# Graph network on one core: lane numbers and exponents read from PSUM, four banks for all sums

## The edit

The lane numbers are copied to bank 7 of PSUM at the start of every pass but the max pass, and the one-hot reads them there. ScalarE writes the exponents that the messages read to bank 5 of PSUM, in one buffer instead of two in SBUF. The plain and relate passes use four banks for their sums instead of eight.

```diff
--- before.py
+++ after.py
@@ -45,7 +45,7 @@
 SC_TURNS = EC // SC_U
 STAGE_TURNS = (SC_TURNS - SC_TURNS // 2, SC_TURNS // 2)
 assert SC_TURNS * SC_U == EC and SC_TURNS % 2 == 1
-BANKS = {"max": 8, "plain": 8, "relate": 8, "attend": 4}
+BANKS = {"max": 8, "plain": 4, "relate": 4, "attend": 4}
 PRIME = U
 BIG = 2.0 ** 100
 LN_EPS = 1e-5
@@ -191,7 +191,6 @@
         lane = sb("lane", [P, 1])
         parts_a = sb("parts_a", [P, 3, B * H], BF16)
         OHK = sb("OHK", [P, 3, U * B], BF16)
-        EX = sb("EX", [P, 2, U * H])
         exs = sb("exs", [P, B * H])
         st1 = sb("st1", [P, B])
         st2 = sb("st2", [P, B])
@@ -295,6 +294,8 @@
         RT_ps = psf[:, 512:512 * 4].bitcast(BF16)[:, 0:SC_U * P].rearrange("p (c n) -> p c n", n=P)
         T_ps = psf[:, 4 * 512:5 * 512].bitcast(BF16)
         EDM_ps = ps[:, 6, 0:U * 2 * H]
+        iota_ps = ps[:, 7, 0:P]
+        EX = ps[:, 5, 0:U * H]
         XT_ps = psf[:, 0:NB * D]
         Y_ps = psf[:, 3 * 512:3 * 512 + NB * D]
 
@@ -918,7 +919,7 @@
                     if ahead:
 
                         act.wait_ge(s_msg, i * (2 * PU) + (att * PAIRS + (ahead - 1) * PU))
-                    nc.scalar.activation(EX[:, g, :], SC[:, :], ACT.Exp).then_inc(s_ex, 1)
+                    nc.scalar.activation(EX, SC[:, :], ACT.Exp).then_inc(s_ex, 1)
 
                     nc.scalar.activation(M[:, g * U:(g + 1) * U, D:D + H], SC[:, :].rearrange("p (u h) -> p u h", h=H),
                                          ACT.Exp).then_inc(s_den, 1)
@@ -1315,7 +1316,7 @@
 
                     local = dloc[:, bass.ds((i * 2 + ahead) * (U * 4), U * 4)].rearrange("p (u f) -> p u f", f=4)[:, :, 1:2]
                     v.tensor_tensor((NE if kind == "max" else OH)[:, g * U:(g + 1) * U, :],
-                                    iota_n[:, :].unsqueeze(1).to_broadcast([P, U, P]), local.to_broadcast([P, U, P]),
+                                    (iota_n[:, :] if kind == "max" else iota_ps).unsqueeze(1).to_broadcast([P, U, P]), local.to_broadcast([P, U, P]),
                                     ALU.not_equal if kind == "max" else ALU.is_equal).then_inc(s_oh, 1)
 
                 def stage_targets(blocks, i, ahead, tiles=range(U)):
@@ -1380,7 +1381,7 @@
                         dve.wait_ge(rel_landed[g], i * 16 + 16)
                         ins = v.tensor_tensor(M[:, s, 0:D + 1], M[:, s, 0:D + 1], G[:, s, :], ALU.mult)
                     else:
-                        weight = EX[:, g, :].rearrange("p (u h) -> p u h", h=H)[:, 2 * q:2 * q + 2, 0:heads]
+                        weight = EX.rearrange("p (u h) -> p u h", h=H)[:, 2 * q:2 * q + 2, 0:heads]
                         c = D // heads
                         ins = v.tensor_tensor(M[:, s, 0:D].rearrange("p u (h c) -> p u h c", h=heads),
                                               G[:, s, 0:D].rearrange("p u (h c) -> p u h c", h=heads),
@@ -1450,6 +1451,8 @@
                             if kind == "relate" and k in (1, 3):
                                 message(i, g, k // 2 + 2)
 
+                if kind != "max":
+                    L(v.tensor_copy(iota_ps, iota_n[:, :]))
                 one_hot(0, 0, 0)
                 if kind == "attend":
                     stage_targets(load_blocks(dve, o, 0, U), 0, 0)
```

## What the kernel has to compute

```python
# layer 0: attention, one head
v = leaky_relu(a1[row] + a2[col], 0.01)
m = segment_max(v, row)
ev = exp(v - m[row])
out = segment_sum((ev / segment_sum(ev, row)[row])[:, None] * h[col], row)
# layer 1: three times
agg = segment_sum((h @ W)[row] * norm[:, None], col) + b
# layer 2: three times, four heads of 64
e = leaky_relu(e_src[src] + e_dst[dst], 0.2)
ex = exp(e - segment_max(e, dst)[dst])
out = segment_sum(h[src] * (ex / (segment_sum(ex, dst)[dst] + 1e-16))[:, :, None], dst) + b
# layer 3
m = clifford_linear(h[src] * rel[etype], msg_w, msg_b) * gate * norm
h_agg = segment_sum(m, dst)
```

## The kernel as it stood

| | |
|---|---|
| median of 3 executions | 8145.31 us (8137.32 to 8147.84) |
| profiled execution | 8168.15 us, span 8166.4 us |
| VectorE busy | 5399.1 us (66%) |
| GpSimd busy | 5228.1 us (64%) |
| TensorE busy, matmul | 4767.1 us (58%) |
| ScalarE busy | 938.3 us (11%) |
| chain that ended last | GpSimd 44%, issue 23%, VectorE 15%, DMA 10%, TensorE 7% |
| mean granted TensorE clock | 0.697 |

### Profiler output for the unedited kernel

How to read it: one execution, slowest core, us unless ns; L and a number is a source line. 1 busy time by engine, 2 the same in 40 slices (tenths; PEclk the granted TensorE clock), 3 DMA queues, 4 the chain that set the end, 5 groups by cost and what they waited for, 6 DMA issues and landing times.

```text
span 8166.4 us, 104107 instructions
## 1 busy us (share of the span) xinstructions
PE 4767.1 (58%) x26022; PEld 3299.8 (40%) x26022; DVE 5399.1 (66%) x12661; ACT 938.3 (11%) x1655; POOL 5228.1 (64%) x4886
## 2 busy tenths in 40 slices
PE   0364555557755774765677456774566456663664
PEld 0354224444434442443344344444444344442343
DVE  7866984347773445445444787778878697776666
ACT  0010000002221001000000102220122102220001
POOL 3887307777776776777777707773377607764771
PEclk9856985557766666565665667776777668776667
DMA  1000000013345335334433633335233623335662
GB/s 43 2 2 2 5 21 2 2 19 98 98 107 136 102 101 132 101 102 107 128 102 101 142 106 89 98 97 145 72 98 98 134 79 98 98 80 146 196 194 65
DMA packets 408119, 723.88 MB, mean 89 GB/s; under 512 B 108974, under 2 KB 259959, under 8 KB 408055
## 3 DMA queue, kind: packets, MB, share of 16 engines
q0 software_dynamic: 217760, 522.02, 26.0%
q1 hardware_dynamic: 190295, 201.12, 7.9%
HBM read 632.57 MB, written 89.75 MB: 88 GB/s over the span
## 4 chain that ended last, share of the span: by engine, by line
POOL 44%; issue 23%; DVE 15%; DMA 10%; PE 7%; DVEq 1%; ACT 0%; POOLq 0%; ACTq 0%; SPq 0%
POOL G L516 40%; POOL early L532 4%; DMA early<-relation_table,rec_dst 3%; DMA relation_rows<-early 2%; DMA G<-node_table,rows 2%; DVE G L1537 2%; PE ps L786 1%; DVE HY L1160 1%; DVE HY L1162 1%; PE ps L588 1%; DVE HY L1159 1%; PE ps L730 1%; DVE HY L1529 1%; DMA G<-score_table,rows 1%; DVE OHK L1526 1%
## 5 line engine op out<-in xcount | busy, mean ns | idle before, releaser
L516 POOL DMA_INDIRECT G<-node_table,rows x3080 | 3127.7, 1015 | 1608.8 <-issue 911.8
L789 PE MATMUL ps<-HY,OHA 128*128 128x264 f32 (+1 forms) x4400 | 1725.8, 540 | 1019.1 <-DVE HY L1385 670.7
L1400 DVE TENSOR_TENSOR acc<-acc,ps 128x256 f32 (+2 forms) x3520 | 1488.0, 423 | 1205.3 <-PE ps L786 1035.5
L789 PEld LDWEIGHTS ps<-HY,OHA 128*128 128x128 f32 x4400 | 1050.7, 260 | 1503.8 <-DVE HY L1385 874.4
L786 PE MATMUL ps<-G,OHA 128*128 128x256 f32 x2640 | 1229.1, 615 | 619.9 <-DMA G<-node_table,rows 587.3
L786 PEld LDWEIGHTS ps<-G,OHA 128*128 128x128 f32 x2640 | 719.0, 301 | 1129.0 <-DVE acc L1400 654.4
L1385 DVE TENSOR_TENSOR HY<-G,EX 128x512 f32<-128x512 f32 x880 | 608.0, 691 | 436.2 <-DMA G<-node_table,rows 407.9
L516 POOL DMA_INDIRECT G<-score_table,rows x440 | 439.1, 998 | 445.3 <-ACT rows L906 323.7
L495 POOL DMA_INDIRECT records_src<-stage,idx x425 | 613.1, 1443 | 143.8 <-issue 121.9
L532 POOL DMA_INDIRECT early<-relation_table,rec_dst x440 | 569.5, 1294 | 211.7 <-DMA relation_rows<-early 108.3
L516 POOL DMA_INDIRECT G<-node_table_scaled,rows x440 | 457.7, 1040 | 245.5 <-issue 131.3
(11 more groups left out here) (391 smaller groups left out, 6270.1 us busy)
## 6 DMA issues: line engine op xcount, KB each, us to landing
relation_rows<-early SPq DMA_DIRECT2D x440, 128.5 KB, 3.8
HY<-relation_rows SPq DMA_DIRECT2D x55, 1028.0 KB, 6.2
G<-node_table,rows POOLq DMA_INDIRECT x3080, 2.8
OHA<-source_low_rows SPq DMA_DIRECT2D x165, 256.0 KB, 3.2
node_table<-HY SPq DMA_DIRECT2D x7, 3200.0 KB, 14.2
G<-score_table,rows POOLq DMA_INDIRECT x440, 2.3
early<-relation_table,rec_dst POOLq DMA_INDIRECT x440, 4.4
G<-node_table_scaled,rows POOLq DMA_INDIRECT x440, 2.8
```

What stands on the lines that cost most here:

```text
L516: pool.indirect_dma_start(out=d_(k), out_offset=None, in_=t_, in_offset=bass.IndirectOffsetOnAxis(ap=rows[:, k, c_:c_ + 1], axis=0)).then_ ...
L789: last = nc.tensor.matmul(ps[:, bank, 0:w], OH[:, s, :], M[:, s, 0:w], start=True, stop=True)
L1400: ins = v.tensor_tensor(part, part, ps[:, k % BANKS[kind], 0:w], ALU.add)
```

## Measured

The kernel now needs 2.9% less time.

| | before | after |
|---|---|---|
| median | 8145.21 us (8137.32 to 8147.84) | 7907.87 us (7896.18 to 7909.34) |
| span of the profiled execution | 8166.4 us | 7906.2 us |
| GpSimd busy | 5228.1 us | 4985.0 us |
| VectorE busy | 5399.1 us | 5396.4 us |

The ratio is 0.9707, with a 95% interval of 0.969 to 0.9724: the change saves 237 us.

The account below looks back on a forecast made before the run. GpSimd's gather issues, 1.25 us apart, were taken to set the pace of the sum passes. Stretching of 216 + 42 = 258 us, less 20, gave 238: 8145 - 238 = 7907 us, between 7870 and 8020.

Parts of the forecast that it names:

- That the issues pace the passes: Sum passes: GpSimd's gather issues follow each other in 1.25 us, 0.95 work and 0.30 gap, and VectorE's messages wait.
- The sum: Gather issues: stretching of 216 us on 3080 issues plus 42 on 440, less 20, saves 238 us.
- The 20: Estimated 20 us taken off the gain for relate messages that still block and for new collisions.
- What blocks: two inputs in SBUF: Gather issues: a VectorE instruction with both inputs in SBUF, running when an issue begins, stretches it; one example 0.67 us.
- The step that failed: Gather issues: once the one-hot reads lane numbers from PSUM, issues were to keep 0.95 us.
- whether one buffer would cost something: Exponents: a single buffer was to cost nothing, since new exponents wait for scores behind all messages of the group before.
- a message that started 0.28 us behind an issue: Trace of the kernel before: such a message was read as not stretching the issue.
- That PSUM reads and four banks cost nothing: One-hot keeps 1.22 us and four banks hold nothing; the opposite, 0.3 us a group, gave 8277 us, slower at 0.04.

## Looking back

### Why the prediction was right in its time and what it missed

**The main cause.** GpSimd's gather issues set the pace of eight of the nine passes, and an issue that begins while VectorE runs an instruction with both inputs in SBUF is held until that is over. In the kernel before two kinds of instruction did it: the one-hot, which compares lane numbers with the places of the edges, and the message, which multiplies gathered rows with exponents. There all 374 gather issues that began with more than 0.16 us of a one-hot left took over 0.96 us; in the kernel after it was 2 of 426, both at 0.962. The change leaves such an instruction neither in the plain nor, but for short ones, in the attend passes; the messages of the relate pass still are such. The mean issue of the node table fell from 1015 to 945 ns, GpSimd's busy time in the eight passes by 238.1 us and the passes by 238.2 us. The median moved from 8145 to 7908 us, and 7907 were predicted.

**That the issues pace the passes** was read from issues 1.25 us apart with nothing but a gap of 0.30 between them, and from VectorE's waits for gathered rows. It held: a plain or attend pass now takes 550 us, which is 440 times 1.25.

**The sum** put the stretching at 216 us for the node table and 42 for the relate pass, and left 20 for relate messages that would go on blocking. It held term by term: 3127.7 - 2911.4 = 216.3 us and 457.7 - 435.9 = 21.8 us. In the relate pass the mean stayed at 991 ns, and (991 - 945) x 440 is 20 us. The 20 had been estimated without a row. The trace of the kernel before has them: 90 issues of its relate pass were held by messages, 20.7 us together, and 91 after, 20.1 us. The trace of the kernel after shows one of these:

```profile
7501.84 1.30 DVE L1382 TENSOR_TENSOR HY<-HY,G 128x514 f32<-128x514 f32 x2 [0.29 <-issue]
7502.15 1.19 POOL L517 DMA_INDIRECT G<-node_table_scaled,rows  x1 [0.30 <-ACT rows L907]
```

Two messages there, still with both inputs in SBUF, run behind each other from 7501.84, and the issue at 7502.15 takes 1.19 us.

**What blocks: two inputs in SBUF.** This held. With the inputs exchanged, so that the lane numbers came from SBUF and the places from PSUM, the kernel took 7914.6 us and its issues 945 ns: one input out of SBUF is enough, whichever it is. The Trainium skill (SBUF — State Buffer, Who interferes with whom) has a VectorE instruction with two SBUF inputs contend with a GpSimd instruction that reads SBUF, and one with at most one SBUF input, outside the 2-port modes, not; the trace agrees, with 1.62 us for an issue inside the old one-hot and 0.94 inside the new.

**The step that failed** is "With the lane numbers in PSUM the issues keep 0.95 us". It gave the stretching outside the relate pass to the one-hot alone, and asked of the exponents only whether one buffer would cost something. With the lane numbers in PSUM and the exponents in SBUF the issues averaged 982 ns and the kernel took 8029 us; only both together gave 7908. By the prediction's own rule a message, whose rows and exponents both lay in SBUF, holds an issue that begins inside it. But it had read a message that started 0.28 us behind an issue, and so held nothing, and no others. That the time came out right was luck in this step: the two means that it summed held the stretching by both, and the change moved the exponents too.

The trace of the kernel before shows messages that hold issues. This is its first attend pass:

```profile
1901.12 0.69 DVE L1385 TENSOR_TENSOR HY<-G,EX 128x512 f32<-128x512 f32 x1
1901.41 1.21 POOL L516 DMA_INDIRECT G<-node_table,rows  x1 [0.30 <-issue]
```

The message ends at 1901.81 and the issue that began inside it at 1902.62. The table counts, over the four attend passes, the issues that took more than 0.96 us, by the instruction inside which they began, and gives what they took over 0.945 us:

| kernel | median | held by one-hots | held by messages |
|---|---|---|---|
| before | 8145 us | 188, 125 us | 107, 34 us |
| only the exponents in PSUM | 8134 us | 220, 151 us | none |
| lane numbers in PSUM, exponents in SBUF | 8029 us | 1, 0.0 us | 346, 114 us |
| after | 7908 us | 2, 0.0 us | none |

So each of the two takes over much of what the other had held, and the gains of the two moves do not add up. In the first attend pass the messages alone cost nearly as much (37 us) as one-hots and messages together before (41): from 1900 to 2300 us the mean issue was 1035 ns with the exponents in SBUF, against 1037 before.

A reading of the traces explains the taking over. An issue held by a one-hot ends about 0.81 us after it, and the next one starts 0.30 later. In the kernel before one such one-hot ends at 5311.04, the issue that it held at 5311.85, and the next issue starts at 5312.16, ahead of the message at 5312.79, which therefore does not hold it. Without that holding the issues fall elsewhere against VectorE's instructions: in the kernel with only the lane numbers in PSUM two messages of one group held issues, which took 1.38 and 1.25 us. That the phases work this way is read from the traces; no run shifted them by themselves.

**That PSUM reads and four banks cost nothing** held. The one-hot took 1219 ns with an input in PSUM and 1220 before, a message 685 against 691. With four banks alone the kernel took 8141.9 us, where the kernel before took 8146.7 beside it, a ratio of 0.9998 (0.9989 to 1.0008). One exponent buffer cost nothing either: with two in PSUM it took 7913 us, with one 7908.

### What to carry to other kernels

Where GpSimd issues gathers without a pause, look for long issues and see which VectorE instruction runs when they begin. If both its inputs lie in SBUF, move one of them into PSUM: here either input of the one-hot would do, the issues came down to 945 ns, and the one-hot took 1215 to 1219 ns against 1220. Count the held issues over whole passes, by the instruction that holds them, and treat every such instruction at once, since one holds more when another is gone. Here the lane numbers (with the four banks, which changed nothing) were worth 118 us, the exponents alone 13, and both together 237. One stretch of a timeline shows a cause in that stretch only; what a part of a change is worth needs a run with that part alone.

### What was not expected of the hardware

A held issue ended 0.81 to 0.84 us after the one-hot or message that held it, in all the passes of the kernel before and of the one with only the lane numbers in PSUM: 5311.85 behind a one-hot that ended at 5311.04, 1904.72 behind a message that ended at 1903.91, 1906.28 behind one that ended at 1905.45. An issue alone takes 0.94, so about 0.13 us of it seem to be over when it is stopped. An issue that begins in the last 0.12 us of such an instruction is, but for a few (5 of 370), not lengthened.

Which of the two begins first decides, but for ties. In the traces of all eight kernels 330 issues had such an instruction begin up to 0.13 us behind them, and none of them took over 0.96 us. Near a tie it is VectorE that waits, and not for long. This is the first attend pass of the kernel before:

```profile
1902.92 0.73 DVE L1385 TENSOR_TENSOR HY<-G,EX 128x512 f32<-128x512 f32 x1 [0.78 <-DMA G<-node_table,rows]
1902.93 0.95 POOL L516 DMA_INDIRECT G<-node_table,rows  x1 [0.30 <-issue]
```

A message that began less than some 0.04 us ahead of an issue, or up to 0.03 us behind it, ended 0.72 to 0.73 us after the issue had begun, wherever it had begun itself, and the issue kept its 0.94 to 0.96 (198 such messages in the four traces with the exponents in SBUF). An undisturbed message takes 0.69, so the issue seems to hold VectorE back only until 0.03 us after its own start, an estimate from these two numbers. With the exponents in SBUF the longest of 880 messages therefore took 767 ns, with a median of 692.

The Trainium skill (SBUF — State Buffer, Summary: rules for kernel authors) has the second of the two to issue block fully until the first finishes, where VectorE has two SBUF inputs and the GpSimd instruction reads SBUF, as the issue does for its row numbers. Here that holds for an issue behind VectorE, which waits for the whole one-hot or message. VectorE behind an issue is held for 0.08 us at most and not for the issue's 0.94, and there the measurement decides.
